# Adding a tile's own features by an identity product on TensorE, and scaling the graph product in ScalarE's copies out of PSUM

## What was changed

In step 1 the sum of 26 products stays open in PSUM, and a 27th product with the identity matrix as weights adds the tile's own two feature blocks to it. A new semaphore, `sg_added`, counts these products. ScalarE copies each half of each tile from PSUM to `gr` with the row factor as the scale of the copy: four copies of 128x256 a group, placed behind the copies 1 to 4 of the second tile's attention, or, in the slot without a group to end, ahead of the copies of the logits. VectorE's additions and scalings of step 1 are gone, and with them its wait for the graph products. Step 0 is as before.

```diff
--- before.py
+++ after.py
@@ -211,6 +211,7 @@
         xs_stored = [sem(f"xs_stored{a}") for a in range(TILES)]
         gr_ready = sem("gr_ready")
         gr_copied = sem("gr_copied")
+        sg_added = sem("sg_added")
         op_copied = sem("op_copied")
         part_ready = sem("part_ready")
         part_stored = [sem(f"part_stored{a}") for a in range(TILES)]
@@ -522,8 +523,13 @@
                                         dst = sg[a][:, :].rearrange("p (c d) -> p c d", c=2)
                                     else:
                                         rhs, dst = feat[:, j, 0:D + 1], sg[a][:, 0:D + 1]
-                                    last = pe.matmul(dst, slab[p % 2][:, b, :], rhs, start=j == 0, stop=j == NT - 1)
+                                    last = pe.matmul(dst, slab[p % 2][:, b, :], rhs, start=j == 0, stop=step == 0 and j == NT - 1)
                                 last.then_inc(slab_used, 1)
+                            if step:
+                                own = feat[:, bass.ds(TILES * (g + 1) + a, 1), 0:2 * D + 2].rearrange(
+                                    "p t (c d) -> p (t c) d", c=2)[:, :, 0:D]
+                                pe.matmul(sg[a][:, :].rearrange("p (c d) -> p c d", c=2), ident[:, :], own,
+                                          start=False, stop=True).then_inc(sg_added, 1)
 
                 slots(slot, pe)
 
@@ -582,12 +588,28 @@
                         wait(act, pt_used, n - 1)
                         act.activation(pt[i][:, 0:blocks * P], tr[i][:, 0:blocks * P], ACT.Copy).then_inc(tr_copied, 1)
 
+                    def graph(a, half):
+                        t = TILES * g + a
+                        if half == 0:
+                            act.wait_ge(sg_added, t + 1)
+                            act.wait_ge(tr_done, entries_before(1, g - 1) if not isinstance(g, int) or g >= 2 else entries_before(1, 0))
+                        last = act.activation(gr[par][a][:, half * D:(half + 1) * D], sg[a][:, half * D:(half + 1) * D], ACT.Copy,
+                                              scale=(rcol, rrow)[half][:, bass.ds(t, 1)])
+                        if half:
+                            last.then_inc(gr_ready, 1)
+
                     es = e[1 - par]
+                    if step and solve and not end:
+                        for a in range(TILES):
+                            for half in range(2):
+                                graph(a, half)
                     for a in range(TILES):
                         if end:
                             base = entries_before(step, g - 1)
                             for k in range(PASSES):
                                 copy_bank(base + a * PASSES + k, (a * PASSES + k) % 2, min(BLOCKS, NT - k * BLOCKS))
+                                if step and solve and a == 1 and 1 <= k <= 2 * TILES:
+                                    graph((k - 1) // 2, (k - 1) % 2)
 
                             act.wait_ge(pt_used, ax_done(step, g - 1, a))
                             if step == 0:
@@ -762,33 +784,20 @@
                         def feature(a, first):
                             return feat[:, ts[a], first:first + D].rearrange("p t d -> p (t d)")
 
-                        dve.wait_ge(slab_used, sg_done(step, g, TILES - 1))
-
-                        if step == 0:
-                            if not isinstance(g, int) or g >= 2:
-                                dve.wait_ge(tr_done, entries_before(0, g - 1))
-                                dve.wait_ge(gr_copied, TILES * (g - 1))
-                            for a in range(TILES):
-                                dve.tensor_scalar(T["rs"][:, a:a + 1], sg[a][:, D:D + 1], 1.0, 1e-12, ALU.add, ALU.max)
-                                dve.tensor_tensor(gr[par][a][:, 0:D], sg[a][:, 0:D], feature(a, 0), ALU.add)
-                            dve.drain()
-                            dve.tensor_copy(rowsum[:, both], T["rs"][:, :])
-                            dve.reciprocal(cols[:, 0, :], T["rs"][:, :])
-                            dve.drain()
-                            dve.tensor_copy(rrow[:, both], cols[:, 0, :])
-                            for a in range(TILES):
-                                dve.tensor_scalar(gr[par][a][:, 0:D], gr[par][a][:, 0:D], cols[:, 0, a:a + 1], None, ALU.mult)
-                        else:
-                            dve.wait_ge(tr_done, entries_before(1, g - 1) if not isinstance(g, int) or g >= 2 else entries_before(1, 0))
-                            dve.tensor_copy(cols[:, 0, :], rrow[:, both])
-                            dve.tensor_copy(cols[:, 1, :], rcol[:, both])
-                            for a in range(TILES):
-                                dve.tensor_tensor(gr[par][a][:, 0:D], sg[a][:, 0:D], feature(a, 0), ALU.add)
-                                dve.tensor_tensor(gr[par][a][:, D:2 * D], sg[a][:, D:2 * D], feature(a, D + 1), ALU.add)
-                            dve.drain()
-                            for a in range(TILES):
-                                dve.tensor_scalar(gr[par][a][:, 0:D], gr[par][a][:, 0:D], cols[:, 1, a:a + 1], None, ALU.mult)
-                                dve.tensor_scalar(gr[par][a][:, D:2 * D], gr[par][a][:, D:2 * D], cols[:, 0, a:a + 1], None, ALU.mult)
+                        dve.wait_ge(slab_used, sg_done(0, g, TILES - 1))
+                        if not isinstance(g, int) or g >= 2:
+                            dve.wait_ge(tr_done, entries_before(0, g - 1))
+                            dve.wait_ge(gr_copied, TILES * (g - 1))
+                        for a in range(TILES):
+                            dve.tensor_scalar(T["rs"][:, a:a + 1], sg[a][:, D:D + 1], 1.0, 1e-12, ALU.add, ALU.max)
+                            dve.tensor_tensor(gr[par][a][:, 0:D], sg[a][:, 0:D], feature(a, 0), ALU.add)
+                        dve.drain()
+                        dve.tensor_copy(rowsum[:, both], T["rs"][:, :])
+                        dve.reciprocal(cols[:, 0, :], T["rs"][:, :])
+                        dve.drain()
+                        dve.tensor_copy(rrow[:, both], cols[:, 0, :])
+                        for a in range(TILES):
+                            dve.tensor_scalar(gr[par][a][:, 0:D], gr[par][a][:, 0:D], cols[:, 0, a:a + 1], None, ALU.mult)
                         dve.drain().then_inc(gr_ready, TILES)
 
                     def row_max(a):
@@ -1205,7 +1214,8 @@
                     if solve:
                         if end:
                             dve.wait_ge(xs_ready, per_tile(step, g - 1) if not isinstance(g, int) or g >= 1 else 0)
-                        graph()
+                        if step == 0:
+                            graph()
                         if end:
                             dve.wait_ge(probed, PROBE_PASSES * (rounds(step, g) + EARLY[step]))
                             together(early_probe(par, EARLY[step] - 1))
```

## The program it belongs to

```python
S = S + eye(n)
Rf = S / clip(S.sum(axis=1, keepdims=True), 1e-12)
Rb = S / clip(S.sum(axis=0), 1e-12)[:, None]
Xf, Xb, Xa = X, X, X
for s in range(2):
    A = adj_from_feats(Xa, W1, W2, W3)   # logits, top-p threshold of each row, softmax
    Xf = Rf @ Xf                         # graph product
    Xb = Rb @ Xb                         # graph product
    Xa = A @ Xa
    Z = Z + (Xf @ U1[s] + Xb @ U2[s] + Xa @ U3[s])
out = x + layernorm(X + Z) * gamma + beta
```

## Where the time went without the edit

| what | before |
|---|---|
| median of three runs | 2743.35 us (2741.74 to 2744.4) |
| the profiled execution's own time | 2743.15 us |
| span of the profiled execution | 2741.5 us |
| TensorE matmul busy | 2132.9 us, 78% |
| VectorE busy | 2091.7 us, 76% |
| ScalarE busy | 1235.8 us, 45% |
| granted TensorE clock, mean | 0.919 of full speed |

### Its profile

How to read it: one execution, slowest core, us unless ns; L and a number is a source line. 1 busy time by engine, 2 the same in 40 slices (tenths; PEclk the granted TensorE clock), 3 DMA queues, 4 the chain that set the end, 5 groups by cost and what they waited for, 6 DMA issues and landing times.

```text
span 2741.5 us, 31624 instructions
## 1 busy us (share of the span) xinstructions
PE 2132.9 (78%) x8490; PEld 1462.2 (53%) x8490; DVE 2091.7 (76%) x5870; ACT 1235.8 (45%) x1632; POOL 119.7 (4%) x171
## 2 busy tenths in 40 slices
PE   2759985888898989145867999595989999899655
PEld 1547764666676777033425556263565566466344
DVE  1488787787887878842488888888898888888883
ACT  3435542455444545014334655352555654654331
POOL 1010000000000000000000000000000000000001
PEclk9979997999999999568988999797999999999877
DMA  5344443344444441003220211111112111211100
GB/s 130 109 109 104 94 96 93 81 106 104 96 103 97 115 114 50 10 2 113 78 66 1 70 38 45 49 34 44 38 35 66 38 45 56 64 30 45 38 16 20
DMA packets 94434, 181.00 MB, mean 66 GB/s; under 512 B 8832, under 2 KB 54336, under 8 KB 94272
## 3 DMA queue, kind: packets, MB, share of 16 engines
q1 hardware_dynamic: 86784, 135.07, 16.5%
q0 software_dynamic: 7488, 44.31, 8.4%
HBM read 158.89 MB, written 20.45 MB: 65 GB/s over the span
## 4 chain that ended last, share of the span: by engine, by line
DVE 38%; PE 33%; issue 12%; ACT 9%; DVEq 5%; DMA 2%; SPq 0%; ACTq 0%; POOL 0%; POOLq 0%
PE ax L452 17%; DVE e L1138 7%; DVE w L843 5%; PE tr L432 4%; DVE w L987 4%; DVE found L991 4%; PE sg L525 3%; ACT e L603 2%; PE lg L462 2%; DVEq L755 2%; DVE e L1148 2%; DVE negmax L797 2%; PE op L497 2%; ACT junk L648 2%; ACT e L630 2%
## 5 line engine op out<-in xcount | busy, mean ns | idle before, releaser
L525 PE MATMUL sg<-feat,slab 128*128 128x257 f32 (+1 forms) x2704 | 895.4, 489 | 46.8 <-DMA slab<-in_adjt 46.8
L525 PEld LDWEIGHTS sg<-feat,slab 128*128 128x128 f32 x2704 | 508.3, 190 | 423.6 <-issue 318.7
L648 ACT ACTIVATE junk<-e,minus_t 128x3327 bf16<-128x3327 f32 x144 | 442.2, 3071 | 263.5 <-DVE minus_t L836 224.2
L583 ACT ACTIVATE pt<-tr 128x512 f32<-128x512 f32 (+1 forms) x442 | 239.1, 558 | 695.7 <-PE tr L432 693.2
L432 PE MATMUL tr<-ident,e 128*128 128x128 f32 x1352 | 211.3, 285 | 283.9 <-DVEq L1156 170.5
L452 PE MATMUL ax<-xa,pt 128*128 128x256 f32 x1352 | 343.0, 401 | 97.8 <-ACT pt L583 97.8
L432 PEld LDWEIGHTS tr<-ident,e 128*128 128x128 f32 x1352 | 175.2, 148 | 326.3 <-DVEq L1156 126.5
L452 PE MATMUL ax<-feat,pt 128*128 128x256 f32 x1352 | 329.1, 388 | 6.5 <-ACT pt L583 6.5
L452 PEld LDWEIGHTS ax<-xa,pt 128*128 128x128 f32 x1352 | 259.7, 202 | 136.5 <-ACT pt L583 64.4
L843 DVE SCALAR_TENSOR_TENSOR w<-e,tx 128x3327 f32<-128x3327 f32 x84 | 309.6, 3686 | 9.1 <-issue 2.3
L452 PEld LDWEIGHTS ax<-feat,pt 128*128 128x128 f32 x1352 | 249.7, 194 | 42.9 <-ACT pt L583 8.7
(11 more groups left out here) (251 smaller groups left out, 1804.7 us busy)
## 6 DMA issues: line engine op xcount, KB each, us to landing
slab<-in_adjt SPq DMA_DIRECT2D x104, 448.0 KB, 3.4
xa<-in_adjt POOLq DMA_DIRECT2D x52, 832.0 KB, 8.9
slab<-in_adjt SPq DMA_DIRECT2D x104, 384.0 KB, 3.2
part_dram<-part SPq DMA_DIRECT2D x26, 256.0 KB, 4.0
part<-part_dram SPq DMA_DIRECT2D x26, 256.0 KB, 3.9
xa<-in_x SPq DMA_DIRECT2D x1, 3328.0 KB, 15.3
qh<-q_hi SPq DMA_DIRECT2D x52, 64.0 KB, 2.4
ql<-q_lo SPq DMA_DIRECT2D x52, 64.0 KB, 2.5
```

What stands on the lines that cost most here:

```text
L525: last = pe.matmul(dst, slab[p % 2][:, b, :], rhs, start=j == 0, stop=j == NT - 1)
L583: act.activation(pt[i][:, 0:blocks * P], tr[i][:, 0:blocks * P], ACT.Copy).then_inc(tr_copied, 1)
L648: act.activation(junk[:, 0:N], es[a][:, 0:N], fn, bias=minus_t[:, a:a + 1], accum_out=into[:, a:a + 1]).then_inc(probed, 1)
```

## A guess before measuring

VectorE was taken to bound step 1. 16 us gained in the first solving slot, 0 in the steady groups and added work hidden in gaps gave 2727 us, 0.6% faster, between 2722 and 2735 us.

## Measured

The kernel now needs 0.77% less time.

The changed kernel takes 2723.26 us (median of four runs, 2721.55 to 2726.32) against 2743.88 us before in the same comparison. The ratio is 0.9923, with a 95% interval of 0.9907 to 0.9939: some 20.6 us, or 0.8%, are gone.

The account below looks back on a forecast made before the run.

Parts of the forecast that it names:

- The first solving slot: Step 1's first solving slot: probes start about 17 us earlier, the row maximum 16 us earlier, and this gain stays.
- the terms of the sum: First solving slot: logits copied by 1366.70 + 1.57 = 1368.27, plus about 0.9 us for identity products; row maximum about 1369.4.
- The steady groups: Step 1's steady groups: 3 to 5 us of VectorE work removed per group, gain 0, as VectorE waits for the same probes.
- The two identity products of a group: TensorE, step 1: two added products cost about 2 x 511.1 / 1185 = 0.9 us a group and fit into gaps.
- the 3.9 us read from one group: TensorE before its next attention: 3.9 us left for the first transposes, from products done at 1645.7 to ScalarE copying at 1649.6.
- The four copies: ScalarE, step 1: four added copies a group, about 0.48 us each, fit behind copies that leave it idle for 1.57 us.
- The other side: TensorE tighter in most groups: 0.9 + 1.9 = 2.8 us lost in each of 12, 2761 us; slower by over 0.2%: chance 0.04.

## Review

### Why the prediction was right, and where it was short

The main cause of the gain is one wait. In step 1's first solving slot VectorE stood 14.96 us for the graph products ahead of probes that do not need them, and the change took this wait away. With that wait alone put back into the changed kernel, and no work behind it, the time rose from 2723.3 to 2735.7 us; with only the order of VectorE's work in that one slot changed in the kernel before, all of the work kept, the time fell from 2743.1 to 2731.6 us.

- *The first solving slot gains 16 us.* Right in the mechanism, 0.8 us too much in the size. The row maximum there was forecast to start at about 1369.4 us (the terms of the sum add up to 1369.2) and to be held by the logits; it started at 1371.38 us and was held by the logits' copies. Measured from the step's first row maximum (1314.20 us before, 1315.38 us after), it came 71.47 - 56.00 = 15.5 us earlier. The run with the wait put back gives 12.4 us for it by its median and 13.6 us by the trace of step 1, the run with the order changed 11.6 and 15.6 us.
- *The steady groups gain 0, since VectorE waits for ScalarE's probes directly behind the graph work.* Right for the work: the wait for the probes took it up, with 5.86 to 6.01 us after in the eleven groups behind the first where 0.21 to 1.18 us had stood before. The stretches of step 1 that hold this work became only 0.8 us shorter in all, and the one group where VectorE had come later than the probes gave that much. But the step counted nothing else in these groups, and there it fell short. The stalls at the first instruction behind VectorE's loop over further windows fell from 27.2 to 19.0 us, 8.2 us, and they lie on the path: the stretches that hold them became 8.3 us shorter. With short stand-ins in the place of the removed instructions, hidden behind the wait for the probes, the time rose from 2723.3 to 2730.5 us.
- *The two identity products of a group cost about 0.9 us and delay nothing.* Half the true cost. The price was the mean of a row of the trace, 511.1 / 1185 us, times two; but the trace lists each of these products as two rows, and the two products of a group take 4 x 0.43 = 1.7 us. In the first solving slot this lies on the path: from the first graph product to the first product of the logits TensorE took 44.28 us before (1318.52 to 1362.80 us) and 45.99 us after (1319.61 to 1365.60 us). It is the larger part of what the row maximum came later than forecast. In the later slots the products delayed no attention, as forecast: TensorE still waits for ScalarE ahead of the attention in all twelve slots that solve and end a group, though the shortest of these waits is 1.16 us. The gap was nearer to its end than the 3.9 us read from one group had it.
- *The four copies take 0.48 us each and fit into ScalarE's gaps.* Right in the later slots: they took 0.47 to 0.48 us, and ScalarE was idle for 1.20 us or more ahead of the next transposed bank in all twelve. In the first solving slot, where they stand ahead of the logits' copies, they put these off by 0.3 us.
- *The other side, TensorE too tight, 34 us lost against 16 gained.* It did not come about, for the gap that is named above. With the identity products at their true cost its price would have been 1.7 + 1.9 = 3.6 us in each of 12 groups, 43 us.

The forecast of 2727 us lies within 3.7 us of the measured 2723.3 us for the reason that it gave, but by the trace of step 1 the change gained 24.0 us and not 16: a third of the gain, the shorter stalls, was foreseen by nothing in it, and that they were a gain and not a loss is luck. With the order alone changed, without them, the time was 2731.6 us, also inside the forecast range of 2722 to 2735 us.

What the shorter stalls are is shown in part. With the stand-ins the long stall sits one instruction further along in three of its four groups, and one of the profile's two queues of kind "instruction" moves 125 packets, as before, where the changed kernel moves 121; the four long stalls come and go with these four packets in all six kernels that were measured. So they seem to hang on where VectorE's code lies and on its being loaded; that the engine stands until a block of code behind the skipped loop has arrived is argued from this and was not tried by itself. The Trainium skill has a rule of this kind on the page "Runtime: NRT & Kernel Launch", under "Instruction fetch mechanics": a taken branch to a target outside the window of code at hand makes the engine wait for a fetch. No run here shows the fetch itself; the 2.2 to 2.5 us by which the long stalls exceed the short ones of 1.3 us, right behind the loop, are in line with it, while the stall that stands one instruction behind the branch's target is not named by it.

### What to carry to other kernels

Before work is moved off the busiest engine, look for what that engine waits for directly behind it; if the next wait ends at the same time either way, the work was free, and only a wait that went with it can bring something, so try first whether a change in order removes that wait. Here one reordered call gave more than half of the gain at no cost to any engine. A change of some dozen instructions a slot, in a program with loops and skipped bodies, can shift the time by several microseconds though the work itself was free (7.2 us here), and a stand-in with as many instructions tells that apart from the work. And before a mean of a row is taken as the price of one instruction of the program, count the rows: here one product was two of them.

### What the runs showed of the hardware that was not expected

- The first instruction behind the loop on VectorE stalls for 1.3 to 2.0 us in most groups, and before for 3.55 to 3.76 us in four of 13, with nothing in the profile to release it; with the stand-ins the longer stall moved to the instruction behind it (2.55 to 3.19 us in three groups).
- The added instructions of TensorE and ScalarE cost what their neighbours cost: 0.86 us for an identity product with an f32 tile of 128x512, listed as two matmuls of 0.43 us, and 0.47 to 0.48 us for a copy of 128x256 from PSUM with a scale for each row.
